# Expert rows scattered to fixed rows per token and read back by plain loads, and stores split into 96 and 15 rows

**Trace summary.** One profiled execution on the slowest core, in us unless ns is written; L12 is line 12 of the kernel. 1 busy time (PEld: TensorE's weight loads), 2 busy tenths in 40 slices (PEclk: granted clock), 3 DMA queues, 4 the chain that ended last, 5 costly groups with the idle time before them and its releaser, 6 DMA issues.

```text
span 202.1 us, 3189 instructions
## 1 busy us (share of the span) xinstructions
PE 178.8 (88%) x1178; PEld 160.8 (80%) x1180; DVE 83.9 (41%) x326; ACT 49.2 (24%) x141; POOL 40.3 (20%) x50
## 2 busy tenths in 40 slices
PE   7989999999999999999999999999999999940400
PEld 3767788577799999999999999999999999820100
DVE  0213954987765202431561462551421303623920
ACT  2000027583022113203212312313303213230510
POOL 3000660110012210030021011021030186880200
PEclk9999999999999999999999999999999999997555
DMA  6999300012097486079349439739469223220021
GB/s 190 376 390 329 138 25 2 0 46 69 16 371 290 146 329 225 3 285 316 99 148 362 185 83 337 273 135 365 188 208 362 114 52 92 47 69 26 11 65 46
DMA packets 10742, 34.42 MB, mean 170 GB/s; under 512 B 3060, under 2 KB 5640, under 8 KB 7524
## 3 DMA queue, kind: packets, MB, share of 16 engines
q1 hardware_dynamic: 7972, 31.78, 44.3%
q0 software_dynamic: 2752, 2.41, 4.6%
HBM read 31.70 MB, written 2.46 MB: 169 GB/s over the span
## 4 chain that ended last, share of the span: by engine, by line
PE 71%; DMA 7%; POOL 7%; issue 4%; DVE 2%; SPq 2%; ACT 1%; POOLq 0%; DVEq 0%; ACTq 0%
PE bank L725 30%; PE bank L818 15%; POOL y_tok L501 7%; PE bank L558 4%; PE bank L547 3%; DMA patch_sb<-patches 3%; PE bank L578 3%; PE bank L700 2%; DMA y_tok<-expert_rows,early_idx 2%; PE bank L691 2%; DMA expert_rows<-y_sb 2%; PE bank L535 2%; PE bank L636 2%; PE bank L716 1%; PE bank L588 1%
## 5 line engine op out<-in xcount | busy, mean ns | idle before, releaser
L725 PE MATMUL bank<-xT,w_sb 128*128 128x208 f32 (+6 forms) x512 | 76.2, 307 | 0.1
L725 PEld LDWEIGHTS bank<-xT,w_sb 128*128 128x128 f32 x512 | 73.8, 190 | 0.5 <-DVE xT L1295 0.4
L1307 DVE TENSOR_TENSOR hid<-gated,bank 128x208 f32<-128x208 f32 (+6 forms) x64 | 21.0, 329 | 73.9 <-ACT gated L971 73.9
L818 PE MATMUL bank<-hid,w_sb 128*128 128x208 f32 (+5 forms) x224 | 35.0, 314 | 0.0
L818 PEld LDWEIGHTS bank<-hid,w_sb 128*128 128x128 f32 x224 | 33.1, 190 | 0.2
L971 ACT ACTIVATE gated<-bank 128x208 f32<-128x208 f32 (+6 forms) x64 | 19.9, 312 | 51.9 <-PE bank L725 49.8
L491 POOL DMA_INDIRECT xg<-h_rows,tok_idx x14 | 13.5, 967 | 95.4 <-DVE tok_idx L1192 93.2
L501 POOL DMA_INDIRECT y_tok<-expert_rows,early_idx x12 | 16.7, 1392 | 13.8 <-DMA expert_rows<-y_sb 10.8
L547 PE MATMUL bank<-patch_sb,tok_w_sb 128*128 128x288 f32 x48 | 12.2, 410 | 0.6 <-DMA patch_sb<-patches 0.6
L954 ACT ACTIVATE yT<-bank 128x416 f32<-128x416 f32 (+5 forms) x7 | 3.2, 461 | 38.6 <-PE bank L818 38.6
L547 PEld LDWEIGHTS bank<-patch_sb,tok_w_sb 128*128 128x128 f32 x48 | 8.9, 190 | 3.9 <-DMA patch_sb<-patches 1.5
(11 more groups left out here) (154 smaller groups left out, 171.2 us busy)
## 6 DMA issues: line engine op xcount, KB each, us to landing
w_sb<-w SPq DMA_DIRECT2D x24, 1024.0 KB, 7.2
patch_sb<-patches SPq DMA_DIRECT2D x6, 288.0 KB, 5.0
attn_w_sb<-attn_w SPq DMA_DIRECT2D x1, 1024.0 KB, 7.6
tok_w_sb<-tok_w SPq DMA_DIRECT2D x3, 256.0 KB, 3.5
h_rows<-h SPq DMA_DIRECT2D x5, 111.0 KB
out<-pre SPq DMA_DIRECT2D x5, 111.0 KB
expert_rows<-y_sb SPq DMA_DIRECT2D x2, 208.0 KB
cst<-consts SPq DMA_DIRECT2D x1, 374.0 KB, 5.0
```

The source lines that it names most:

```text
L725: last = pe.matmul(bank[:, m % 4, which * SLOTS:which * SLOTS + width], w13_sb[:, par, which, c0:c0 + 128], x[:, k, 0:width], start=(k == ...
L818: last = pe.matmul(bank[:, 4, m * w:(m + 1) * w], w2_sb[:, par, t, m * 128:(m + 1) * 128], hid[:, t, 0:w], start=(t == 0), stop=(t == MT - 1))
L1307: dve.tensor_tensor(hid[:, m, 0:w], gated[:, m % 2, 0:w], bank[:, m % 4, SLOTS:SLOTS + w], ALU.mult).then_inc(s_hid, 1)
```

**Old kernel.**

- time, median of 3 (lowest to highest): 204.87 us (204.43 to 205.21)
- time of the profiled execution: 203.91 us
- span of its profile: 202.1 us
- PE busy (matmul): 178.8 us, 88%
- DVE, ACT, POOL busy: 83.9, 49.2, 40.3 us
- DMA moved: 34.42 MB, 170 GB/s on average

**Task.**

```python
router_logits = jnp.einsum('bsh,he->bse', x, gate)
routing_weights, selected = jax.lax.top_k(router_logits, 2)
routing_weights = jax.nn.softmax(routing_weights, axis=-1)
tok_w = jnp.einsum('bsk,bske->bse', routing_weights, onehot)
g = jnp.einsum('bsh,ehi->ebsi', x, experts_w1)
u = jnp.einsum('bsh,ehi->ebsi', x, experts_w3)
eo = jnp.einsum('ebsi,eih->ebsh', silu(g) * u, experts_w2)
out = layernorm(x + jnp.einsum('ebsh,bse->bsh', eo, tok_w))
```

**Change tried.** Each slot of a pass now carries a third number beside the two of its token id: whether the expert is that token's second choice. From it VectorE makes a row `choice * HOME + token`, a fixed place in DRAM. GpSimd scatters the result rows of each pass there, two indirect stores a pass; pass 6 (LATE) goes to a table of its own, one row per token, and slots without a token go to spare rows. The tables are first filled with zeros by seven stores. SP reads both choices of each group by one plain load after passes 0 to 5, and the late table by six loads after pass 6. ScalarE scales the late rows, GpSimd adds them, and VectorE takes the weighted sums of the first three groups inside pass 7. The row indices by choice (L1230 to L1283) fall away. Pass 0's own slots now need their numbers too, so its selection and 12 small matmuls are added. In pass 7 the transposes of pass 6's rows come after the first gate block instead of the second. Stores of `h1` and `out` are split into the rows up to a multiple of 16 and the rest: 96 and 15, and 32 and 5.

```diff
-                sp.dma_start(h1_dram[g * GT:g * GT + GROUP[g], :], h1[0:GROUP[g], g, :]).then_inc(s_h1_dram, 16)
+                for p0, p1 in parts(g):
+                    sp.dma_start(h1_dram[SLOTS + g * GT + p0:SLOTS + g * GT + p1, :], h1[p0:p1, g, :]).then_inc(s_h1_dram, 16)
...
-                if p < LAST:
-                    h = HALF_W[p]
-                    sp.wait_ge(s_yr, p + 1)
-                    sp.dma_start(y_dram[ROW[p]:ROW[p + 1], :].rearrange("(t p) d -> p t d", p=h),
-                                 y_sb[0:h, par]).then_inc(s_y_dram[par], 16)
+            early_stored(sp)
+            token_rows(lambda g: s_y_tok[g])
+            all_stored(sp)
+            for g in range(NG):
+                n = GROUP_P[g]
+                sp.dma_start(late_tok[0:n, g], y_late[SLOTS + g * GT:SLOTS + g * GT + n, :]).then_inc(s_late_tok[g], 16)
...
             for g in range(NG):
                 finished(sp, g, s_out, s_out_late)
-                sp.dma_start(out_rows[g * GT:g * GT + GROUP[g], :], out_sb[0:GROUP[g], g, :]).then_inc(s_out_dram, 16)
+                for p0, p1 in parts(g):
+                    sp.dma_start(out_rows[g * GT + p0:g * GT + p1, :], out_sb[p0:p1, g, :]).then_inc(s_out_dram, 16)
...
+            def scatter(p):
+                par, h = p % 2, HALF_W[p]
+                rows = y_late if p == LATE else y_home
+                pool.wait_ge(s_home, HOME_ORDER.index(p) + 1)
+                pool.wait_ge(s_yr, p + 1)
+                if 0 < p < LATE:
+                    pool.wait_ge(s_y_dram[1 - par], 16 * ST * ((p + 1) // 2))
+                for t in range(ST):
+                    pool.indirect_dma_start(rows[:, :], bass.IndirectOffsetOnAxis(home_idx[0:h, p, t, :], 0),
+                                            y_sb[0:h, par, t, :], None).then_inc(s_y_dram[par], 16)
-            token_rows(0, early_idx, FIRST_ROWS, lambda g: s_y_tok0[g])
-            pool.wait_ge(s_y_dram[0], 16 * (E // 2))
-            token_rows(1, early_idx, LAST_ROW, lambda g: s_y_tok[g])
+            gather(1)
+            for p in range(2, E):
+                gather(p)
+                scatter(p - 2)
+            scatter(LAST - 1)
+            for g in range(NG):
+                n = GROUP[g]
+                pool.wait_ge(s_late, g + 1)
+                pool.wait_ge(s_mix, g + 1)
+                pool.tensor_tensor(mix3[0:n, g, :], late_tok[0:n, g, :], mix[0:n, g, :], ALU.add).then_inc(s_mix3, 1)
...
+                    if m == 4 and p == 0:
+                        pe.wait_ge(s_sel, 2)
+                        pe.wait_ge(s_home, 1)
+                        slot_tokens(0, HALF_W[0], tid_b[:, 0]).then_inc(s_idx_mm, 1)
...
             act.activation(y_last[:], bank[0:WIDTH[LAST], LAST_Y_BANK, 0:D], ACT.Copy).then_inc(s_yr, 1)
+            act.wait_ge(s_last_w, 1)
+            for g in range(NG):
+                n = GROUP[g]
+                act.wait_ge(s_late_tok[g], 16)
+                act.activation(late_tok[0:n, g, :], late_tok[0:n, g, :], ACT.Copy, scale=last_w[0:n, 0, g:g + 1]).then_inc(s_late, 1)
...
+                    if p == LAST and SUM_AT <= m:
+                        g = (m - SUM_AT) // 2
+                        if m % 2 == 0:
+                            sum_first(g, s_y_tok, 16, s_partly)
+                        else:
+                            sum_second(g, s_partly, s_mix)
```

More of the change, by code:

```diff
@@ L40 @@
 LAST = E - 1
-ROW = tuple(1 + sum(WIDTH[:p]) for p in range(E))
-FIRST_ROWS, LAST_ROW = ROW[LAST - 1], ROW[LAST]
+GROUP_P = [-(-n // 16) * 16 for n in GROUP]
+HOME = (NG - 1) * GT + GROUP_P[-1] + 5
+SECOND = 1024.0
+ZERO_ROWS = HOME // 2
+ZERO_P = ZERO_ROWS // (2 * ST)
+ZERO_DMAS = 7
 TANH_IN = 3
+HOME_ORDER = (1, 0) + tuple(range(2, E - 1))
+LATE = LAST - 1
+SUM_AT, SUM_G = 2, 3
 SPLIT = NG // 2
@@ L59 @@
 C_IOTA = C_SIN + T
-C_ROW0 = C_IOTA + SLOTS
-C_LT = C_ROW0 + E
+C_SLOT = C_IOTA + SLOTS
+C_LT = C_SLOT + ST
 C_TID = C_LT + E * E
@@ L175, in vit_layer @@
         picked_b = sb("picked_b", [GT, NG, E], BF16)
-        first = sb("first", [GT, NG, E])
-        second = sb("second", [GT, NG, E])
-        pos1 = sb("pos1", [GT, NG, E])
+        pos1 = sb("pos1", [GT, NG, 1])
         place = sb("place", [GT, NG, E])
[L180 to L187, removed]
+        second_k = sb("second_k", [GT, NG, E])
+        signed = sb("signed", [GT, NG, E])
+        pick_t = sb("pick_t", [GT, 2, NG, E])
         count_f = sb("count_f", [GT, E])
@@ L206, in vit_layer @@
         choice_w = sb("choice_w", [GT, 2, NG])
[L207 to L211, removed]
+        weight_t = sb("weight_t", [GT, 2, 2, NG])
+        last_picked = sb("last_picked", [GT, 2, NG])
+        last_second = sb("last_second", [GT, 2, NG])
+        last_first = sb("last_first", [GT, 2, NG])
+        last_w = sb("last_w", [GT, 2, NG])
         sel0 = rope_t[0:GT].rearrange("p a b c -> p (a b c)")[:, 0:NG * SLOTS].rearrange("p (g s) -> p g s", g=NG)
-        sel = sb("sel", [GT, 2, NG, SLOTS], BF16)
+        sel = sb("sel", [GT, 3, NG, SLOTS], BF16)
         selT = sb("selT", [WIDTH[LAST], NG, GT])
@@ L292, in vit_layer @@
         s_idx = sem("s_idx")
+        s_home = sem("s_home")
+        s_home_sum = sem("s_home_sum")
         s_gathers = sem("s_gathers")
@@ L306, in vit_layer @@
         s_selT = sem("s_selT")
-        s_y_tok0 = [sem(f"s_y_tok0_{g}") for g in range(NG)]
         s_y_tok = [sem(f"s_y_tok{g}") for g in range(NG)]
+        s_late_tok = [sem(f"s_late_tok{g}") for g in range(NG)]
+        s_last_w = sem("s_last_w")
+        s_late = sem("s_late")
         s_partly = sem("s_partly")
+        s_mix3 = sem("s_mix3")
         s_mix = sem("s_mix")
@@ L325, in vit_layer @@
         o_idx = sem("o_idx")
+        o_home = sem("o_home")
+        o_home_sum = sem("o_home_sum")
+        o_scatters = sem("o_scatters")
+        o_stored = sem("o_stored")
+        o_tid = sem("o_tid")
         o_xg = sem("o_xg")
@@ L354, in all_stored, with early_stored, rows_after, parts @@
         def all_stored(eng):
-            eng.wait_ge(s_y_dram[0], 16 * (E // 2))
-            eng.wait_ge(s_y_dram[1], 16 * (E // 2 - 1))
+            early_stored(eng)
+            eng.wait_ge(s_y_dram[0], 16 * ST * (E // 2))
+        def early_stored(eng):
+            eng.wait_ge(s_y_dram[0], 16 * ST * (E // 2 - 1))
+            eng.wait_ge(s_y_dram[1], 16 * ST * (E // 2 - 1))
+        def rows_after(p):
+            return 0 if p == LAST else 1
+        def parts(g):
+            whole = GROUP[g] // 16 * 16
+            return (0, whole), (whole, GROUP[g])
         def finished(eng, g, by_scalar, by_vector):
@@ L401, in _ @@
             load_w2(0, 0)
-            sp.wait_ge(s_setup, 4)
-            sp.dma_start(y_dram[0:1, :], zero_row[:]).then_inc(s_zero_row, 16)
+            sp.wait_ge(s_setup, 3)
+            sp.dma_start(h1_dram[0:SLOTS, :].rearrange("(p r) d -> p r d", r=ST), y_sb[:, 0]).then_inc(s_zeros, 16)
+            for rows, n in ((y_home, 4), (y_late, 2)):
+                for r in range(n):
+                    sp.dma_start(rows[SLOTS + r * ZERO_ROWS:SLOTS + (r + 1) * ZERO_ROWS, :].rearrange("(p r) d -> p r d", r=2 * ST),
+                                 y_sb[0:ZERO_P].rearrange("p a t d -> p (a t) d")).then_inc(s_zeros, 16)
             for g in range(NG):
                 finished(sp, g, s_h1, s_h1_late)
-                sp.dma_start(h1_dram[g * GT:g * GT + GROUP[g], :], h1[0:GROUP[g], g, :]).then_inc(s_h1_dram, 16)
+                for p0, p1 in parts(g):
+                    sp.dma_start(h1_dram[SLOTS + g * GT + p0:SLOTS + g * GT + p1, :], h1[p0:p1, g, :]).then_inc(s_h1_dram, 16)
             sp.wait_ge(s_order, 1)
@@ L424, in _, with token_rows @@
                     load_w2(e, par)
-                if p < LAST:
-                    h = HALF_W[p]
-                    sp.wait_ge(s_yr, p + 1)
-                    sp.dma_start(y_dram[ROW[p]:ROW[p + 1], :].rearrange("(t p) d -> p t d", p=h),
-                                 y_sb[0:h, par]).then_inc(s_y_dram[par], 16)
+            def token_rows(done):
+                for g in range(NG):
+                    n = GROUP_P[g]
+                    sp.dma_start(y_tok[0:n, g], homes[g * GT:g * GT + n]).then_inc(done(g), 16)
+            early_stored(sp)
+            token_rows(lambda g: s_y_tok[g])
+            all_stored(sp)
+            for g in range(NG):
+                n = GROUP_P[g]
+                sp.dma_start(late_tok[0:n, g], y_late[SLOTS + g * GT:SLOTS + g * GT + n, :]).then_inc(s_late_tok[g], 16)
             sp.wait_ge(s_most, 1)
@@ L443, in _ @@
                         sp.dma_start(w2_sb[:, 0], w2[bass.ds(e, 1)].rearrange("o p m d -> (o p) m d")).then_inc(o_w, 16)
-                        row = sp.snap(p * SLOTS + (LAST_ROW + c * PASS_ROWS))
                         sp.wait_ge(o_yr, n + 1)
-                        sp.dma_start(y_dram[bass.ds(row, SLOTS), :].rearrange("(t p) d -> p t d", p=SLOT_T),
-                                     y_sb[:, 0]).then_inc(o_y_dram, 16)
```

(165 more changed lines are left out.)

94 lines of the change are left out of this document (53 added, 41 removed).

**Forecast.** It took TensorE to bound the kernel until pass 7, then twelve y gathers issued serially by GpSimd. 204.87 - 5.8 (first root) - 4.7 (stores) + 1.6 (added work) = 196.0 us, range 193.0 to 200.0.

**Effect.** Change in run time: -5.1%.

The kernel after takes 194.4 us (median of four runs, 193.35 to 196.21) against 205.04 us for the kernel before beside it; the ratio is 0.9486, 95% interval 0.9425 to 0.9547. Ratios are taken from the fast runs alone; of all runs told here one counts as slow, 201.78 us with the split stores in the kernel before, and it is left out of its ratio but not of its median. The profiled execution took 193.47 us, its span is 191.5 us against 202.1.

A forecast was written before the change was run, and what follows sets the result against it.

The forecast's parts named there:

- The row of gathers: After pass 7: twelve y gathers, issued one after another by GpSimd at 1.38 us each, hold up the sums.
- The rival: Plain-loads run, kernel before: the path is the DRAM trip itself; only landing shrinks, 4.9 to 2.2 us; about 202.3 us.
- the first root 5.8 us earlier: After pass 7: without the gathers, the first root, at 188.28 us before, comes about 5.8 us earlier.
- the scaling of the late rows: Before the first root: six scalings at 0.60 us, like the normalisation, run to about 181.2 us.
- a scatter: After pass 6: two scatters at 1.4 to 1.7 us and a landing of 4.91 end near 174.2 us.
- a plain load: Late rows after pass 6: plain loads land from about 177 us on, estimated at 2.5 us.
- The stores: End of kernel: 96-row stores spread over all DMA engines; the rest takes 3.9 us instead of 8.6, gaining 4.7.
- the simpler one: Rival for the 74-row cut of the out stores: two smaller stores instead of one helped; 194 to 195 us.
- The cost in front: Passes 0 and 1: 12 small matmuls, 0.96 us, and a later selection, about 0.6 us; 1.6 us lost.
- The way to a slower kernel: Scattered row writes land at 15 us instead of 4.91, late loads in six serial steps; about 206 us; slower 0.03.

**Why the prediction was right, and where a term was off.**

The change made the kernel faster by 10.6 us, 205.04 to 194.4 us (ratio 0.9486, interval 0.9425 to 0.9547), where 196.0 us was forecast. The main cause has two parts of like size, both behind the last expert's products: a row of gathers on GpSimd is gone from the path (7.04 us in the profiles), and the stores of the result drain faster and keep more DMA engines busy, up to eight tenths of the 16 instead of one to two (5.12 us). Another 0.38 us, which the forecast did not name, went between the first root and the last normalisation. Against them stand 1.94 us in front.

**The row of gathers.** The forecast said that after the last pass twelve gathers, issued by GpSimd one after another at 1.38 us each, hold up the sums. That was right, and more narrowly: the six that wait for the store of pass 6, the last pass that goes through DRAM. They began at 171.95 us, the last was issued at 180.61 and landed 4.91 us later, while the last expert's rows were out at 177.16. With these six alone replaced by plain loads of fixed rows, in the kernel before, the time fell from 204.39 to 197.06 us (ratio 0.9617), and the first root of the last norm came 2.68 us after the last expert's rows instead of 11.12. The rival, that the trip through DRAM is the cost and only its landing would shrink, priced that run at 202.3 us and falls.

**How much of it.** Forecast: the first root 5.8 us earlier, before the cost in front. Measured: 7.04 us. The term that was mis-sized is the scaling of the late rows on ScalarE: six at 0.60 us, 3.6 us in all, taken from a normalisation. They took 2.49 us together (496 ns each, and they overlap), 1.1 of the 1.2 us that were missed. Two more terms were off and it did not matter: a scatter was put at 1.4 to 1.7 us to issue and 4.91 to land and took 0.94 and 2.46, and a plain load was put at 2.5 us, for which no row was given, and took 2.2. The late rows were loaded near 178.4 us, before the last expert's rows left the bank at 179.10, and the scalings wait for both.

**The stores.** Forecast: 8.6 us from the last normalisation to the end shrink to 3.9, a gain of 4.7. Measured: to 3.50, a gain of 5.12. The direction had a reason; the 3.9 us were put without a working, so that they came close is in part luck. The reason given, that a store of 111 rows uses few engines, was held against the simpler one that two smaller stores are faster than one. Cut at 74 instead of 96 rows, with as many stores and the same bytes, the kernel took 206.7 us instead of 194.4, and the rate settled at 24 GB/s. That the simpler explanation had expected at 194 to 195 us. With whole stores in the kernel after it took 198.46 us, at 71 to 76 GB/s, about three times 24. With the split alone in the kernel before it took 200.32 us against 204.39 (ratio 0.9738). The Trainium skill, "DMA: Bandwidth & Descriptors", section "Why a DMA increments its semaphore by 16 and not by 1", states the rule: a transfer runs on the largest number of engines up to 16 that divides the size of its slowest dimension on both sides, and, issued as these are, on the lowest-numbered ones. By it 111 rows go to 3 engines, 74 to 2, 37 to 1 and 96 to 16. The rates agree: 71 to 76 GB/s for 111 rows, and 23 to 25 at the end of both kernels with whole stores, when only the 37 rows of the last group are left. That 74 and 37 rows together keep to about 47 and not 71 GB/s agrees with the second half: the 37 rows share an engine with the 74. Which engines were used, no view here shows.

**The cost in front.** Forecast: 1.6 us, for 12 more small matmuls and a later selection. Measured: 1.93 us at the down product of pass 0. Of this 0.56 us is there when the patch products start, at 11.83 instead of 11.27 us, behind a wait for the patch transfer (5.70 us in one profile, 6.33 in the other) that differs between executions: in two others with the front of the kernel before it is 6.06 and 6.24, and with the 74-row cut, which is like the kernel after up to the last stores, TensorE's chain shows no such wait. There the whole difference at that station is 69.66 - 68.22 = 1.44 us, of which 0.13 is there at the start of pass 0. So the change's own part is about 1.3 us: 0.80 for the matmuls, 0.3 for the later selection, and 0.2 as the gate block is now in two pieces of 4.42 us, where it was one of 8.64. This was read from the traces; no run left these matmuls out, nor the split of the stores of `h1` or the zero fills. What the front costs over many executions stays open too: the two others (the kernel before with split stores, and with plain loads) reach this station at 70.03 and 70.07 us, as late as the kernel after. Of that, 0.41 and 0.47 us are the patch wait, and the rest came where the granted clock fell to about half, 1.2 GHz (0.50 and 0.54 from 48 to 50 us, after TensorE had been busy for 4.57 and 4.54 of the 5 us from 40 to 45); in the three profiles with the front of the kernel after it stayed at 1.00.

**What did not happen.** The way to a slower kernel was a scatter that lands 15 us after its issue. The late one landed 2.4 us after its issue by the profile's DMA view, and the wait of SP says the same: second issue at 171.49 us, first load behind it at 173.95. And the scatters and loads beside passes 1 to 7 cost nothing that shows: the station at the start of pass 0's down product is 1.93 us late, the one at the end of pass 7 is 1.94.

**What is left on the path.** After the change, the scaling (2.49 us) and the table load behind it (1.28 us) stand between the copy of the last expert's rows and the first root, 4.08 us in all. In the kernel before with plain loads, where nothing is scaled and the table load runs beside the last sums, this stretch was 2.68 us. So scattering the rows to fixed places, which is what makes plain loads of the right rows possible, gives back about 1.4 us of what the missing gathers bring. The times say the same: with whole stores of `out` the kernel after took 198.46 us (ratio 0.9727, from 0.9672), and the kernel before with plain loads of fixed rows, its stores whole too, 197.06 (0.9617, up to 0.967).

**What to carry to other kernels.**

When a shuffle through DRAM ends the kernel, move the index to the side that is not last: scatter each pass's rows while the next pass computes, so that only plain loads stand behind the last one. Look at what is left behind the last arithmetic instruction, and at the GB/s there: stores at a small, steady rate may be on few engines, and in these runs the row count of each store decided that, not the number of stores. Where the cut lies decides: at 96 of 111 rows the kernel took 194.4 us, at 74 it took 206.7, and without a cut 198.46.

**What the runs showed of the hardware that was not expected.**

An indirect scatter landed sooner here than an indirect gather, though it costs GpSimd as much to issue. In the kernel after, the two scatters of pass 6, 72 rows each, took 0.94 us to issue, and the two gathers of `xg` for that pass, also of 72 rows, 0.98 and 0.97. All 14 scatters landed 2.4 to 4.6 us after their issue (median 2.6), the 14 gathers of `xg` 4.6 to 7.3 (median 5.9). The gathers of 111 result rows in the kernel before took 1.37 us to issue and about 5 us to land.

The zero fills of the new tables, stores from 76 partitions, ran at 104 GB/s for 10 us on end, while TensorE was busy for 9.99 of the 10. DMA busy tenths and rate of the kernel after, 30 to 40 us:

```profile
DMA  2132221322213223132231221322223122131221
GB/s 115 82 131 98 98 115 82 131 98 98 115 82 131 98 98 131 66 131 98 98 131 82 115 115 82 131 98 98 115 98 115 66 98 115 82 131 82 115 115 82
```

A mean busy share of 0.26 of 16 engines is 4.2 engines. It fits the stores of `out`: 104 GB/s over four engines is 26 each, beside the 24 of one, and 4 divides 76 as 3 divides 111.
